# Writing the squared softmax denominators 32 times in a row on VectorE instead of spreading them on GpSimd

### What does this kernel compute?

```python
def step1(hk, t):
    hk = hk * exp(g_t)[:, :, None, :] + k_t[..., :, None] * s_t[..., None, :]
    return hk, einsum('bhk,bhkm->bhm', q_t, hk)
qv = softmax(ok, axis=-1)                       # over the 64 slots
def step2(hv, t):
    hv = hv * exp(g_t)[..., :, None] + s_t[..., :, None] * v_t[..., None, :]
    return hv, einsum('bhm,bhmv->bhv', qv_t, hv)
out = ov * sigmoid(gate)
og = out.reshape(b, n, H, DK)
og = og * rsqrt(mean(og * og, axis=-1, keepdims=True) + EPS)
out = og.reshape(b, n, d) * norm_w @ Wo
```

### What does the change do?

VectorE's second operation of `denominators` reads Z with a repeat of 32 for both operands and writes all 512 columns of `ZZb` itself. GpSimd's `spread_z`, the buffer `ZZ` and the semaphore `zzb` are gone. In blocks 0 to 5 `denominators` now comes after the two `scale_queries` instead of before them; in block 6 it already stood after both, in block 7 between them, and both stay so.

```diff
@@ head_means(b), TensorE
                 pe.wait_ge(sem["sq"], b + 1)
                 mm(ps[:, C, 0:4 * R], const("headmean", P), flat(sq[:, :, :]), True, False)
-                pe.wait_ge(sem["zzb"], b + 1)
+                pe.wait_ge(sem["zz"], b + 1)
@@ denominators(b), VectorE
                 dve.wait_ge(sem["pexp"], 2 * (b + 1))
                 nc.vector.tensor_reduce(Z[:, :], slots(u[0:R, :, :]), AX_X, ALU.add).then_inc(sem["Z"], 1)
                 dve.wait_ge(sem["Z"], b + 1)
-                nc.vector.scalar_tensor_tensor(out=ZZ[:, :], in0=Z[:, :], scalar=RMS_EPS, in1=Z[:, :],
-                                               op0=ALU.mult, op1=ALU.mult).then_inc(sem["zz"], 1)
+                wait_count(dve, sem["ms_ps"], b)
+                each = Z[:, :].unsqueeze(2).to_broadcast([R, 2 * H, DK])
+                nc.vector.scalar_tensor_tensor(out=ZZb[:, :, :].rearrange("r t (h c) -> r (t h) c", c=DK), in0=each,
+                                               scalar=RMS_EPS, in1=each, op0=ALU.mult, op1=ALU.mult
+                                               ).then_inc(sem["zz"], 1)
@@ blocks 0 to 5 in VectorE's list (fill, step, drain), here step
                 probability(d)
-                denominators(b)
                 scale_queries(b, 0)
                 scale_queries(b, 1)
+                denominators(b)
                 silu_kq(i)
@@ GpSimd
-            def spread_z(b):
-                pool.wait_ge(sem["zz"], b + 1)
-                wait_count(pool, sem["ms_ps"], b)
-                nc.gpsimd.tensor_tensor(ZZb[:, :, :].rearrange("r t (h c) -> r (t h) c", c=DK),
-                                        ZZ[:, :].unsqueeze(2).to_broadcast([R, 2 * H, DK]),
-                                        const("zero")[:, 0:1].unsqueeze(1).to_broadcast([R, 2 * H, DK]), ALU.add
-                                        ).then_inc(sem["zzb"], 1)
@@ step(i), GpSimd (its calls in fill and drain go too)
                 scale_slots(i)
                 dispatch(d)
-                spread_z(b)
```

More of the change, by code:

```diff
@@ L64 @@
  qk_ps q_exp q_ln q_sig qkT v_ps v g_ps g_exp g_ln g_sig
- p_ps p_kept o_ps y1 y0 uT u_ps umax umx pexp Z zz zzb QET_ps QET d0_ps dx_ps d1_ps a0 ax a1 ov_ps
+ p_ps p_kept o_ps y1 y0 uT u_ps umax umx pexp Z zz QET_ps QET d0_ps dx_ps d1_ps a0 ax a1 ov_ps
  ogn sq ms_ps ms_ln rms ogT wo_ps h1 stats2 mv2 ln2 rstd2 nmr hT_ps hT
@@ L123, in program @@
         u = sb("u", [P, 2, HM]); mx = sb("mx", [R, 2 * H])
-        Z = sb("Z", [R, 2 * H]); ZZ = sb("ZZ", [R, 2 * H]); ZZb = sb("ZZb", [R, 2, D])
+        Z = sb("Z", [R, 2 * H]); ZZb = sb("ZZb", [R, 2, D])
         QET = sb("QET", [P, HP, 3 * R])
@@ L1166, in fill @@
                 running_sums(1)
-                denominators(0)
                 scale_queries(0, 0)
                 scale_queries(0, 1)
+                denominators(0)
                 silu_kq(1)
@@ L1182, in fill @@
                 running_sums(2)
-                denominators(1)
                 scale_queries(1, 0)
                 scale_queries(1, 1)
+                denominators(1)
                 residual(0)
@@ L1229, in drain @@
                 probability(2)
-                denominators(4)
                 scale_queries(4, 0)
                 scale_queries(4, 1)
+                denominators(4)
                 silu_kq(5)
@@ L1249, in drain @@
                 probability(3)
-                denominators(5)
                 scale_queries(5, 0)
                 scale_queries(5, 1)
+                denominators(5)
                 silu_kq(6)
@@ L1433, in fill @@
                 centre_sums(1)
-                spread_z(0)
                 scale_slots(1)
@@ L1438, in fill @@
                 centre_sums(2)
-                spread_z(1)
                 scale_slots(2)
@@ L1455, in drain @@
                 dispatch(4)
-                spread_z(6)
                 dispatch(5)
-                spread_z(7)
                 dispatch(6)
```

### Where does the old version spend its time?

One profiled execution on the slowest core, in us unless ns is written; L12 is line 12 of the kernel. 1 busy time (PEld: TensorE's weight loads), 2 busy tenths in 40 slices (PEclk: granted clock), 3 DMA queues, 4 the chain that ended last, 5 costly groups with the idle time before them and its releaser, 6 DMA issues.

```text
span 347.8 us, 7265 instructions
## 1 busy us (share of the span) xinstructions
PE 301.6 (87%) x3000; PEld 270.2 (78%) x3000; DVE 182.3 (52%) x433; ACT 147.7 (42%) x282; POOL 128.4 (37%) x100
## 2 busy tenths in 40 slices
PE   4884989989899999999998895698599999999991
PEld 2573878878788878887887784685489999999990
DVE  2524486786988979978969588430501111001111
ACT  1167185675756646747555443101222223322220
POOL 6006254252764675655707604150130220122222
PEclk9998599999999999999999899555569999999997
DMA  8999400000001010020010001100018875560001
GB/s 242 268 341 422 198 4 2 2 18 7 0 10 37 4 34 13 0 43 5 7 41 14 16 17 30 38 9 16 21 19 221 346 254 197 204 254 23 19 13 29
DMA packets 17706, 29.90 MB, mean 86 GB/s; under 512 B 7449, under 2 KB 13702, under 8 KB 15626
## 3 DMA queue, kind: packets, MB, share of 16 engines
q1 hardware_dynamic: 9858, 25.21, 22.0%
q0 software_dynamic: 7040, 2.92, 3.9%
q10 hardware_dynamic: 776, 1.30, 1.1%
HBM read 23.46 MB, written 5.98 MB: 85 GB/s over the span
## 4 chain that ended last, share of the span: by engine, by line
PE 57%; DVE 14%; ACT 7%; issue 7%; DMA 6%; POOL 3%; SPq 3%; POOLq 0%; DVEq 0%; ACTq 0%
PE ps L228 51%; ACT qsg L691 3%; DMA table<-rows,slot 3%; DVE uT L962 3%; DMA wrs<-in_wr 2%; DVE PAs L1055 2%; PE ps L257 2%; PE ps L320 1%; SPq L181 1%; ACT nl L691 1%; DVE rows L962 1%; DVE st L1076 1%; PE ps L657 1%; DVE PAs L962 1%; POOL sT L1380 1%
## 5 line engine op out<-in xcount | busy, mean ns | idle before, releaser
L1422 POOL DMA_INDIRECT table<-rows,slot x16 | 33.4, 2085 | 43.7 <-issue 40.3
L228 PE MATMUL ps<-gab,w1s 128*128 128x177 f32 x256 | 42.0, 324 | 1.2 <-ACT gab L691 0.6
L1479 POOL DMA_INDIRECT out<-eDx,ix x16 | 15.4, 965 | 74.0 <-DVE ix L1343 59.5
L228 PEld LDWEIGHTS ps<-gab,w1s 128*128 128x128 f32 x256 | 40.7, 197 | 1.8 <-issue 1.8
L1350 DVE SCALAR_TENSOR_TENSOR eDx<-ps,PAs 96x256 f32<-96x256 f32 (+1 forms) x16 | 7.0, 475 | 64.1 <-PE ps L657 64.1
L228 PE MATMUL ps<-ST,w2s 128*128 128x177 f32 x256 | 40.1, 314 | 0.0
L1380 POOL TENSOR_TENSOR sT<-cst,sf 128x712 f32<-128x712 f32 x8 | 16.4, 2048 | 60.6 <-ACT sf L691 60.6
L228 PEld LDWEIGHTS ps<-ST,w2s 128*128 128x128 f32 x256 | 38.6, 189 | 0.0
L228 PE MATMUL ps<-QET,ST 64*89 64x23 f32 (+2 forms) x640 | 29.5, 243 | 7.9 <-DVE PAs L1055 6.7
L228 PEld LDWEIGHTS ps<-QET,ST 64*89 64x89 f32 (+1 forms) x640 | 27.0, 161 | 11.8 <-DVE PAs L1055 7.9
L691 ACT ACTIVATE ST<-ps 128x354 f32<-128x354 f32 x32 | 14.9, 466 | 26.6 <-PE ps L228 26.6
(11 more groups left out here) (138 smaller groups left out, 621.0 us busy)
## 6 DMA issues: line engine op xcount, KB each, us to landing
w1s<-in_w SPq DMA_DIRECT2D x8, 1024.0 KB, 6.5
w2s<-in_w SPq DMA_DIRECT2D x8, 1024.0 KB, 7.1
table<-zero SPq DMA_DIRECT2D x1, 1560.0 KB, 13.1
PAs<-table SPq DMA_DIRECT2D x8, 195.0 KB, 4.4
w2s<-in_patches ACTq DMA_DIRECT2D x2, 441.0 KB, 8.8
w1s<-in_tok_w SPq DMA_DIRECT2D x2, 384.0 KB, 4.1
out<-rows SPq DMA_DIRECT2D x8, 89.0 KB
out<-rows SPq DMA_DIRECT2D x8, 88.0 KB
```

Of the source, the lines that this page charges most:

```text
L228: return nc.tensor.matmul(o, lhsT, rhs, start=start, stop=stop)
L1422: nc.gpsimd.indirect_dma_start(out=table, out_offset=bass.IndirectOffsetOnAxis(ap=slot[:, par, t:t + 1], axis=0), in_=rows[:, par, t, :], ...
L1479: nc.gpsimd.indirect_dma_start(out=out_rows, out_offset=bass.IndirectOffsetOnAxis(ap=ix[0:n, e, t:t + 1], axis=0), in_=yo[0:n, e % YB, t, ...
```

### How long did it take before?

| | |
|---|---|
| time, median of 3 runs | 348.0 us (347.54 to 350.34) |
| profiled execution: time, span | 350.08 us, 347.8 us |
| busy PE (matmul) | 301.6 us, 87% |
| busy DVE (VectorE) | 182.3 us, 52% |
| busy ACT (ScalarE) | 147.7 us, 42% |
| busy POOL (GpSimd) | 128.4 us, 37% |
| chain that ended last | PE 57%, DVE 14%, ACT 7%, issue 7%, DMA 6%, POOL 3% |

### What was expected?

Attention was taken as bound by TensorE and VectorE in turns, with VectorE's turn around the change. From 348.0 us, 4 x 1.1 + 2 x 0.6 = 5.6 us more gave 353.5 us, range 350.2 to 356.5.

### Faster or slower?

Slower: a run takes 2.0% more time than it did.

The changed kernel took 355.2 us (median of 4 runs, 353.29 to 357.95) against 349.1 us for the kernel before in the same comparison (4 runs, 347.54 to 350.34). The ratio is 1.0199, with a 95% interval of 1.0147 to 1.0251: slower by about 6.9 us, of 5.1 to 8.8; the two medians alone stand 6.1 us apart. Executions of one kernel differ by some us (347.54, 348.0, 350.25 and 350.34 before; 353.29, 353.91, 356.5 and 357.95 after). The profiled execution took 356.5 us with a span of 354.7 us; that of the kernel before, 350.08 us, is also one of the longer ones.

What follows compares the result with a forecast made beforehand.

Steps and rivals of the forecast that it cites:

- the steady blocks: Attention stage, four blocks: kT starts 1.1 us later in each, 4 x 1.1 us of the sum.
- the wait until the queries are turned: Steady block, VectorE: idles from 120.13 to about 120.9 us while TensorE turns the queries, a time the sum used to fill.
- half a microsecond of longer write: VectorE, per block: a 512-column write of about 0.67 us replaces the 0.17 us square of 16 columns, 0.5 us more.
- 0.22 us of slack: Steady block, before kT at 123.08 us: VectorE waits 0.22 us for ScalarE, which is subtracted from the delay.
- The price of the write: VectorE's 512-column write: about 0.67 us, judged by the 0.69 us of u of the same shape.
- The filling blocks: Two pipeline-filling blocks with the reordering: 0.6 to 0.9 us taken for them, entered in the sum as 2 x 0.6 us.
- the last two blocks: Order stays; longer write falls ahead of VectorE idle time, such as 3.00 us before the mask at 198.67: counted as nothing.
- the way by which the prediction could have ended on the other side: Removing eight GpSimd operations could shorten VectorE's work, early queries hiding the move: near 347 us; no separate chance given.

### Why was the prediction right, and where it was mis-sized?

The prediction said 353.5 us, from 348.0 and a sum of 5.6 us. The changed kernel took 355.2 us, and the change cost 6.9 us by the ratio of 1.0199 (1.0147 to 1.0251). The direction and the mechanism in the steady blocks were right; a second cost, in the two blocks that fill the pipeline, was left out.

**Main cause.** In each steady block VectorE's sum of the denominators and its write of the squares now stand behind the scaling of the queries and ahead of kT (VectorE's keys for the next block), on the chain that sets the pace. VectorE idles 0.79 us for the transposed queries, which the sum used to cover, and its write takes 0.69 us where the square took 0.17. A block, from one kT to the next, went from 23.67 to 24.67 us, which makes 4 of the 6.9 us. With the whole change in blocks 2 to 7 alone the kernel lost 3.5 us (ratio 1.0101, 1.0063 to 1.0140), and the steady period was again 24.67 us. With the same operations moved behind the first mask, into a wait of VectorE, the period was 23.80 us and the loss 2.5 us (ratio 1.0072, 1.0040 to 1.0105), of which the steady blocks make 0.5.

**The steady blocks.** The prediction put kT 1.1 us later in each of four: the wait until the queries are turned, plus half a microsecond of longer write, less 0.22 us of slack. Measured were 1.00 us. Taken apart, the new order alone (short write, GpSimd still spreading) made the block 0.49 us longer: 0.79 us of wait less 0.29 us of slack, as the time from the last query to kT is when counted from start to start. The long write alone, in the old order, made it 0.20 us longer, near the 0.52 us of longer write less the same slack. The slack can be used only once, which is why both together cost more than the sum of the two.

**The price of the write.** It was put at 0.67 us by an operation of the same shape that took 0.69; it took 0.686. The Trainium skill, "VectorE: DVE Perf Modes", section "The TRN2 errata", gives (N + 151) / 0.96 ns for an fp32 tensor_tensor, which is 691 ns at N = 512; this case's trace agrees with 686 ns for a scalar_tensor_tensor, though both of its operands repeat each value 32 times.

**The filling blocks: the term that was mis-sized.** The prediction gave the two pipeline-filling blocks 2 x 0.6 = 1.2 us, of VectorE's delay alone. VectorE's delay was in fact 0.9 us in block 0 and nothing in block 1, whose kT waits for ScalarE either way. But with the change in blocks 0 and 1 alone the kernel lost 3.2 us (ratio 1.0092, 1.0060 to 1.0124). The rest is TensorE's clock. In the changed kernel the granted clock was 0.64 and 0.79 in the stretches of 3 us that begin at 56 and 59 us, and 0.62 and 0.81 in those that begin at 80 and 83 us, where the kernel before has 1.00. Eight transposes of TensorE behind its wait for VectorE's mask in block 0 took 2.01 us instead of 1.11, and the two blocks lost 1.4 and 1.2 us there. The prediction had not reckoned with the clock at all.

**What was rightly counted as nothing.** In the last two blocks the longer write is taken from idle time of VectorE (3.00 us before the seventh block's mask, 2.08 after): kT came 7.48 us late in the sixth block and 7.43 in the seventh. With an operation of the same size put back on GpSimd the kernel took 354.9 us, ratio 1.0212 (1.0166 to 1.0258), and VectorE's write still took 686 to 689 ns. So the way by which the prediction could have ended on the other side, that GpSimd and VectorE slow each other and VectorE gains by the removal, did not show. About 0.7 us came back later: VectorE's first operation on rows read from the table in HBM started 6.74 us late, not 7.43, mostly as the transfer into the table ahead of it took 10.09 instead of 10.68 us in that execution.

**What stays open.** When the clock falls is not settled. In block 0 the traces divide by the order. It fell in all six with the queries scaled first. It stayed full in the three with the old order there: the kernel before, the long write alone, and the change in blocks 2 to 7. The trace of the changed kernel with the old order put back in block 0, an execution 5 us above that kernel's median, shows a fall too. That kernel's time, 354.8 us (1.0192, 1.0137 to 1.0247), does not decide, as its interval holds both a gain of 1.4 us and none. With the new order in block 0 alone the kernel lost 3.8 us (interval from 2.0): the first kT came 0.37 us later, and the clock fell in block 0 and also in block 1, whose waits had not changed. In block 1 the same waits went with either level: the kernel with an operation put back on GpSimd kept the full clock there and had a longer fall in block 0 instead. With the long write in the old order the clock fell in block 1 only, and the loss was 4.6 us, where VectorE's delays make 1.8 and the fall 1.3.

The clock also falls outside the filling stage. In the traces of the kernel before and the changed kernel, and in three others, it fell between the sixth and the seventh kT (0.70 and 0.73 in the two stretches of 3 us from 192 us in the kernel before); that interval took 29.42 to 29.47 us in them, and 27.78 to 27.93 in the traces without such a fall. So two single traces can differ by 1.7 us here for no reason of the change. The scatter of the times goes with the clock too: of 11 executions of the kernel before in one comparison, the four from 346.58 to 347.45 us had a mean granted clock of 0.925, the longest, 351.26 us, had 0.906. The Trainium skill, "TensorE: Matmul & The Clock Gate", section "What's actually happening", names two states, 1.2 and 2.4 GHz, and says that the point of transition varies, since the monitor runs freely and is not reset when the kernel starts. The traces agree with two states: in stretches of 2 us the changed kernel has 0.71, 0.50 and 0.94 from 56 to 62 us and 1.00 around them. That the free-running monitor explains block 1 was not shown.

### What carries over to other kernels?

Work that is moved between engines is priced by where it lands in the other engine's list: with the same 1.9 us of sum and write a steady block was 0.13 us longer than before when they stood inside a wait, and 1.00 us longer when they stood ahead of the operation that the chain passes through. An operation that covers a wait is worth that wait; before moving it back, look at what the next instruction waits for, and count a common slack only once. Where a change shifts waits of TensorE, allow for its clock as well, above all where a pipeline fills and TensorE has gaps anyway. And before one trace is compared with another, look for falls of the clock that only one of them has.

### What did the runs show of the hardware that was not expected?

A fall of TensorE's clock cost more than the change in the waits ahead of it, and the waits do not tell by their length whether it comes. In block 0 TensorE has two waits around 1.98 us of matmuls. Waits of 1.26 and 0.56 us (the kernel before), and of 1.78 and 0.56 us (with the long write alone), left the clock full, and the eight transposes behind them took 1.11 us. Waits of 0.32 and 1.40 us (the work moved behind the first mask), of 0.32 and 1.90 (the new order in block 0 alone) and of 0.32 and 2.41 (the change) were followed by the lower level, and the transposes took 1.65 to 2.01 us. So neither the longest wait (1.78 us without a fall, 1.40 with one) nor the sum of both (2.34 without, 1.72 with) tells the two groups apart. In block 1 waits of 0.51 and 0.88 us left the clock full in the kernel before, and waits of 0.50 and 0.88 us did not with the new order in block 0 alone. This is a risk to allow for, not a rule.
